# Two waits shifted: the first value tile's low half goes behind the first row maximum in the second block, and the third block's up product waits bank by bank

### What does this kernel compute?

```python
h = film(rmsnorm(x, norm1_w), cond, film1_w, film1_b)
Q, K, V = h @ q_w + q_b, h @ k_w + k_b, h @ v_w + v_b
scores = jnp.einsum('bnd,bmd->bnm', Q, K) * D ** (-0.5)
out = jnp.einsum('bnm,bmd->bnd', jax.nn.softmax(scores, axis=-1), V)
x = x_in + (out @ proj_w + proj_b)                      # ends the second block
h = film(rmsnorm(x, norm2_w), cond, film2_w, film2_b)
return x + (gelu(h @ mlp_w1 + mlp_b1) @ mlp_w2 + mlp_b2)  # third block
```

### What does the change do?

In the second block VectorE's program calls `low_v(g, 0)` not before the loop over b any more, but in its first round, behind the row maximum, the bias and `norm_low_b(g + 1, 0)`, and ahead of `copy_ptb(g, 0)`. The other tiles' `low_v` stay where they were. In TensorE's program the two waits ahead of the third block, each for the last use of bank 0 or bank 1, are taken out; in the third block's first group the same wait for bank 0 stands ahead of `up(0, 0)` and the one for bank 1 ahead of `up(0, 1)`.

```diff
-            pe.wait_ge(bg_free[0], 4 * NG)
-            pe.wait_ge(bg_free[1], 4 * NG)
-
             def up(g, f):
                 n = FT * g + f
                 wait(pe, gelu_done, n - 1)
@@
                     pe.wait_ge(w1_hi_made, NG)
                     pe.wait_ge(w1_lo_made, NG)
                 for f in range(FT):
+                    if first and f < 2:
+                        pe.wait_ge(bg_free[f], 4 * NG)
                     up(g, f)
                     if first and f == 0:
                         transpose_pb(NG - 1, GB - 1)
@@
                 mean_square(g + 1, 2, bssq, bxn, bvar)
                 mean_square(g + 1, 3, bssq, bxn, bvar)
-                low_v(g, 0)
                 if not first:
                     whole_query_bias(g)
                 for b in range(GB):
@@
                     if b < GB - 1:
                         norm_low_b(g + 1, b)
-                    if b > 0:
-                        low_v(g, b)
+                    low_v(g, b)
                     if b > 1:
                         dve.wait_ge(brec, t - 1)
                         residual_b(g, b - 2)
```

### What does the profiler show before the change?

The page is one execution under the profiler, slowest core; times in us unless marked ns, Lnnn a source line. Parts: engine busy times, 40 slices in busy tenths (PEclk is TensorE's granted clock), DMA queues, the critical chain, the costliest instruction groups (busy, mean ns, idle before and its releaser), DMA issues.

```text
span 1523.4 us, 24576 instructions
## 1 busy us (share of the span) xinstructions
PE 1510.5 (99%) x8904; PEld 1230.9 (81%) x8904; DVE 827.6 (54%) x1723; ACT 588.7 (39%) x1877; POOL 581.7 (38%) x506
## 2 busy tenths in 40 slices
PE   8999999999999999999999999999999999999999
PEld 5888888888887668788888888888888888888887
DVE  6777777777766676777766352332525233252522
ACT  4655565656554445555554221221212122121210
POOL 6656676666654545434452211021211102121100
PEclk9999999999999999999999999999999999999999
DMA  7122222222126236444443110010201002020100
GB/s 251 66 98 70 94 81 88 88 77 91 59 81 230 75 134 209 153 143 160 146 131 139 42 69 15 17 66 0 76 7 69 14 17 66 0 76 7 56 0 28
DMA packets 64350, 125.28 MB, mean 82 GB/s; under 512 B 6848, under 2 KB 10944, under 8 KB 64256
## 3 DMA queue, kind: packets, MB, share of 16 engines
q1 hardware_dynamic: 63584, 123.95, 24.0%
q10 hardware_dynamic: 672, 0.10, 0.0%
HBM read 98.67 MB, written 25.36 MB: 81 GB/s over the span
## 4 chain that ended last, share of the span: by engine, by line
PE 94%; DVE 2%; POOL 1%; ACT 1%; issue 1%; DMA 1%; SPq 0%; DVEq 0%; POOLq 0%; ACTq 0%
PE bank L625 27%; PE bank L627 26%; PE bank L626 26%; PE bank L716 4%; PE bank L709 2%; PE bank L727 2%; PE bank L1030 1%; PE bank L766 1%; PE bank L758 1%; PE bank L1055 1%; PE bank L640 1%; PE bank L937 1%; POOL xa L1891 1%; DMA wgb<-wb_t_in 0%; POOL rstd L1888 0%
## 5 line engine op out<-in xcount | busy, mean ns | idle before, releaser
L1850 DVE CAST g_hi<-gf 128x512 fp32r<-128x512 f32 x128 | 68.8, 537 | 427.7 <-ACT gf L1346 427.7
L1346 ACT ACTIVATE gf<-bank,cols 128x512 f32<-128x512 f32 x128 | 88.3, 690 | 514.8 <-PE bank L627 514.8
L1171 ACT ACTIVATE pa<-bank,neg_max 128x128 f32<-128x128 f32 x512 | 181.7, 409 | 136.2 <-DVE neg_max L1464 136.2
L625 PE MATMUL bank<-w_hi,g_hi 128*128 128x512 f32 x512 | 200.5, 392 | 0.0
L625 PE MATMUL bank<-hb_hi,w_hi 128*128 128x512 f32 x512 | 199.3, 389 | 1.0 <-DVE vb_lo L1369 1.0
L627 PE MATMUL bank<-w_hi,g_lo 128*128 128x512 f32 x512 | 199.4, 389 | 0.0
L626 PE MATMUL bank<-w_lo,g_hi 128*128 128x512 f32 x512 | 199.2, 389 | 0.0
L627 PE MATMUL bank<-hb_hi,w_lo 128*128 128x512 f32 x512 | 199.2, 389 | 0.0
L626 PE MATMUL bank<-hb_lo,w_hi 128*128 128x512 f32 x512 | 199.2, 389 | 0.0
L1908 POOL TENSOR_TENSOR xrc<-xrc,b 128x512 f32<-128x512 f32 x32 | 48.6, 1548 | 302.9 <-DMA xrc<-x_dram 302.9
L1936 POOL TENSOR_TENSOR pa<-pa,rec 128x512 f32<-128x512 f32 x128 | 143.1, 1126 | 54.5 <-DVE rec L1487 54.2
(11 more groups left out here) (223 smaller groups left out, 3154.2 us busy)
## 6 DMA issues: line engine op xcount, KB each, us to landing
rows<-st_dram SPq DMA_DIRECT2D x32, 512.0 KB, 4.4
xb<-x_dram SPq DMA_DIRECT2D x60, 256.0 KB, 2.8
xa<-xt_in SPq DMA_DIRECT2D x32, 256.0 KB, 4.1
xra<-xt_in SPq DMA_DIRECT2D x32, 256.0 KB, 2.7
x_dram<-h SPq DMA_DIRECT2D x32, 256.0 KB, 2.0
xrb<-x_dram SPq DMA_DIRECT2D x32, 256.0 KB, 2.8
stage_w<-w_in SPq DMA_DIRECT2D x16, 512.0 KB, 3.9
x_dram<-xrb SPq DMA_DIRECT2D x32, 256.0 KB, 2.1
```

The source lines that it names most:

```text
L625: nc.tensor.matmul(dst, w_hi, a_hi, start=start, stop=False)
L1171: last = nc.scalar.activation(pa[:, j, m, :], scores_bank[j][:, m * P:(m + 1) * P], ACT.Exp, bias=neg_max[:, j * C + m:j * C + m + 1], acc ...
L1346: nc.scalar.activation(gf[f % 2][:], bank[f % 2][:], ACT.Gelu, bias=cols[:, B1_COL + f:B1_COL + f + 1])\
L1850: nc.vector.tensor_copy(g_hi[:, r, :], gf[f % 2][:]).then_inc(g_hi_ready, 1)
```

### How fast was the old version?

| what | value |
|---|---|
| median of 3 runs | 1524.6 us (1524.59 to 1526.93) |
| the profiled execution: its own time, its span | 1525.15 us, 1523.4 us |
| busy: TensorE, its weight load | 1510.5 us (99%), 1230.9 us (81%) |
| busy: VectorE, ScalarE, GpSimd | 827.6 us (54%), 588.7 us (39%), 581.7 us (38%) |
| granted TensorE clock | 1.0 |
| chain that ended last: TensorE, VectorE, all others | 94%, 2%, 1% or less each |
| matmuls with 512 columns at L625 to L627 in the third block | 6 groups of 512, 389 to 392 ns each |

### Did it help?

Change in run time: -0.35%.

The kernel takes 1519.77 us after the change (median of 7 runs, 1519.62 to 1520.54) against 1524.6 us before it (median of 7 runs, 1524.1 to 1526.93). The ratio is 0.9965, with a 95% interval of 0.9955 to 0.9975: faster by 4.8 us, or 0.3%. The profiled execution took 1519.62 us with a span of 1517.8 us, and the granted TensorE clock is 1.0 as before. The chain that ended last has TensorE at 97%, where it had 94%.

The account below looks back on a forecast made before the run. The prediction took TensorE to bound the second and third block; 4.1 us from six waits and 1.15 us where the third block begins sum to 5.3 us, from 1524.6 to 1519.3 us, range 1517.9 to 1521.4.

Parts of the forecast that it names:

- the first tile's exponential: Second block, the group shown: it can start near 671 once the maximum starts some 1.6 us sooner; TensorE's 672.7 then bounds.
- all six waits: Second block: TensorE's waits for the first tile's exponential, 3.2 us idle in total, were to give back 4.1 us.
- the seam: Start of the third block: waiting for bank 0 alone before the first up product gives back 1.38 - 0.23 = 1.15 us.
- The size of a wait: TensorE, second block: each short wait costs 0.75 - 0.23 = 0.52 us, the long one 1.53; together 4.1 us.
- Nothing new waits: Second block: low half ends near 672.3, the third value tile writing that bank comes near 674.3, so no new wait.
- The product with the values: Second block, slower case: pushed 0.69 us in all eight groups while 4.1 us stay, 1529.0 us; chance of slower 0.03.
- The sum: Second block and start of the third: expected gains of 4.1 and 1.15 us, together 5.3 us, giving 1519.3 us.

### Why was the prediction right?

**The main cause.** The gain comes from TensorE, which bounds these blocks and no longer waits in seven places. In six groups of the second block it waited for the first tile's exponential, because VectorE worked through its program in order: it idled 2.34 us for ScalarE's copy of the value tile, made the low half in 0.69 us, did two small operations for the bias (0.97 us), and only then took the maximum of scores that had been ready for 1.9 us. These are rows of the kernel before in group 3 (the eight groups are counted from 0), where TensorE's scores end at 669.66; L1778 is the maximum, L1696 the first small operation and L1787 the last step of the bias:

```profile
669.99 1.30 POOL L1908 TENSOR_TENSOR xrb<-xrb,cb 128x512 f32<-128x512 f32 x1
...
670.57 0.74 DVE L1696 TENSOR_TENSOR rq_full<-rq,cst 128x4 f32<-128x4 f32 x1
...
671.54 0.29 DVE L1778 TENSOR_REDUCE neg_max<-bank 128x1 f32<-128x128 f32 x1
...
671.99 1.57 POOL L1926 TENSOR_SCALAR xnb<-xb,rstd 128x512 f32<-128x512 f32 x1 [0.17 <-POOL rstd L1923]
...
672.12 0.56 DVE L1787 TENSOR_TENSOR neg_max<-neg_max,rq_full 128x1 f32<-128x1 f32 x1
```

With the low half's move alone the kernel took 1520.91 us against 1525.04, 4.1 us less, and all six waits were gone. The seventh wait stood at the seam, where the third block's first up product waited for both banks though it writes only bank 0. With that wait split by bank alone the kernel took 1523.81 us, 1.2 us less; the interval of this ratio reaches over 1, but in the trace the up product starts 0.23 us after the matmul before it instead of 1.38. Together 5.4 us, against 5.3 us for both changes when the 1519.77 us are held against that same 1525.04; in the traces before and after, the two parts are 4.22 and 1.25 us.

**The size of a wait.** The prediction counted a wait not by the idle time shown (0.36 us) but by the time from start to start, 0.75 us, less the 0.23 us at which matmuls of 512 columns follow one another: 0.52 us, five times, and 1.53 us once, 4.1 us in all. Measured: 4.22 us in the stretch of those six waits. The idle times alone, 3.2 us, would have been 1 us short. The reason is that a matmul's shown end (0.39 us after its start) lies later than the next one could have begun, so part of a stall hides under the bar of the matmul before it.

**The seam.** It was expected to give 1.38 - 0.23 = 1.15 us. The trace shows 1.25 us, and 1.19 us with that part alone. ScalarE's table load (1.28 us) and the first activations of the third block cost nothing more: from the last transposition to the last matmul both kernels take 706.91 us.

**Nothing new waits.** The prediction held that the third value tile, which overwrites the bank that the low half frees, comes long after it, by 2.0 us (674.3 against 672.3, in the times of the kernel before). In group 3 after the change the low half ends at 670.34 and the third tile's first matmul starts at 671.91, 1.6 us later, so this margin is smaller than expected and still enough. The product with the values had been named as the place where a slower kernel could come from, by 0.69 us in each group; no wait of TensorE stands there.

**What it did not see.** The prediction had the first tile's exponential near 671 in group 3, 1.7 us sooner than before. After the change it starts at 669.17; TensorE comes to that group 2.15 us earlier, so in the times of the kernel before that is 669.17 + 2.15 = 671.32. The last step of its bias, which took 0.56 us before, takes 0.95 us where it now stands beside an addition on GpSimd. That used up part of the reserve: the transposition could start about 0.51 us after the exponential's start, as it did when it waited (672.72 to 673.23), and it starts 1.39 us after it now, which leaves 0.88 us.

The prediction also took all six waits as one effect of the low half's place. That place was a sufficient cause, as the move alone removed them, but not the only one: they came from a chain of steps on VectorE, and a short wait goes once that chain is 0.52 us shorter (0.97 us less was enough, 0.35 us was not). With the low half still first but the two small operations moved ahead of it, the kernel took 1521.36 us, 3.7 us less, and five of the six waits were gone. With the low half left in place and only the last step of the bias written so that GpSimd does not stretch it, it took 1523.23 us, 1.8 us less: 0.35 us of each wait went and 0.16 us of each short one stayed.

**The half microsecond left.** The prediction was 1519.3 us and the measured median 1519.77. The sum was 5.3 us, the traces differ by 5.5 us in the two blocks, and the medians by 4.8. Most of the difference is the starting value: the kernel before had a median of 1524.6 us in 7 runs and of 1525.04 us in 28 later ones, and from the latter a gain of 5.3 us gives 1519.7. Its single runs reach from 1524.1 to 1527.0 us, those after the change only from 1519.62 to 1520.54; why it varies more is not shown. The first block's length also changes by itself: the first transposition of the second block starts between 577.39 and 578.27 us in the traces of six kernels whose first block is the same.

### What carries over to other kernels?

An engine that works in order passes its wait for one input on to everything behind it. Before a long idle time of a helper engine, look for work whose input is already there and whose result the bounding engine needs next, and put that ahead. Price a stall of TensorE from start to start against the steady spacing, not by the idle time shown. And ask of a producer only whether it beats TensorE's arrival: what brings it further ahead gains no time, but gives a reserve against contention.

### What did the runs show of the hardware?

A VectorE operation with two inputs in SBUF, even of 1 or 4 columns, was held by an addition on GpSimd. Before the change the first of the two small operations (L1696, 128x4) took 0.74 us and ended at 671.31, where GpSimd's `xrb` addition (669.99, 1.30 us) ended at 671.29. After it the last step of the bias (L1785, 128x1) took 0.95 us and ended at 669.14, where GpSimd's addition ended at 669.12. Without that addition beside it the 128x4 operation took 0.15 us in the last group before the change. The step ahead of the last one (L1786), with one tensor and a scalar column, took between 0.212 and 0.216 us in all 28 uses before the change. The Trainium skill, "SBUF — State Buffer", section "SBUF: two separate sides", says that VectorE and GpSimd share one pair of ports under an exclusive lock, held for a whole instruction, and that a VectorE operation with two SBUF inputs needs it. For the additions the trace agrees: the ends lie within 0.02 us of each other.

Beside GpSimd's scaling of `xnb` (1.57 us) it is otherwise: there the operation was held only near the scaling's start. Before the change the last step of the bias began 0.13 to 0.14 us after the scaling in groups 1 to 6, took 0.56 us and ended 0.69 to 0.70 us after the scaling's start. Where it began 0.70 us after the scaling's start (last group before the change) or 0.88 us after it (group 1 after the change), it took 0.16 us, although the scaling ran on.

The kernel in which the two small operations were moved ahead shows three more cases in its last group. The last step began 0.35 us after a scaling's start, took 0.35 us, and ended at 0.70 us too. The first small operation, which began 0.07 us after a scaling's start (787.80), took 0.15 us and was not held, while the second, with one tensor and a constant, began 0.26 us after it, took 0.47 us instead of 0.17, and ended at 0.73 us; so an operation with a single tensor input can be held too. For the scaling, then, the traces do not bear out a lock over the whole recorded duration; the spans of GpSimd in a profile are rough, and what holds VectorE inside the scaling was not tried.

Writing the step with a scalar column did not remove the hold but moved it: the step took 0.21 us, and the next two-input operation behind it (`hb_lo`, 0.26 us after the scaling's start) took 0.97 us instead of 0.68. It was no longer on the exponential's path.

The Trainium skill, "TensorE: Matmul & The Clock Gate", section "Architectural detail: the array is 16× 32×32, not 1× 128×128", says that VectorE's and ScalarE's queues are strictly first in, first out. The trace agrees: before the change VectorE stood idle 2.34 us for the value tile's copy, the maximum's input was ready from 669.66 on, and it took the maximum only at 671.54.
